# Who fetches the second tile's rows, and when the expert tables are made, in a decoder layer with routed experts

## The diff under test

SyncE's `halves_of_ring` fetches the two halves of tile 0 of each two-expert step; a new `second_rows` in ScalarE's program fetches those of tile 1, ahead of the hidden copy of step i-2 and the weight copies of step i. The second table is made after step 2 of the first ring, and no longer before it; it is turned after TensorE's third step. The third table is made in the second ring, and no longer between the two, and the first two rings are otherwise unchanged.

```diff
@@ SyncE
             def halves_of_ring(m):
                 for k in range(XRING):
-                    r = entries(sp, half_rows, (m * XRING + k - NFULL) * 4, 4, NE * SEG - HR)
+                    r = entries(sp, half_rows, (m * XRING + k - NFULL) * 4, 2, NE * SEG - HR)
                     w(sp, y_sent[k], m * 32)
-                    for j in range(2):
-                        for h in range(2):
-                            sp.dma_start(xg[k][h * HR:h * HR + HR, j, :], rows_dram[bass.ds(r[2 * j + h], HR), :])\
-                                .then_inc(xg_in[k], 16)
+                    for h in range(2):
+                        sp.dma_start(xg[k][h * HR:h * HR + HR, 0, :], rows_dram[bass.ds(r[h], HR), :]).then_inc(xg_in[k], 16)
@@ TensorE
-            turn_rows(0, 0)
-            pe.wait_ge(table_step, FULL_STEPS + SECOND_STEPS)
-            turn_table(FULL)
-            for s in range(1, XRING + 2):
+            for s in range(XRING + 2):
                 tiles(s, 0, XRING)
-            pe.wait_ge(table_step, FULL_STEPS + SECOND_STEPS + TABLE_STEPS)
-            turn_table(NHALF)
+                if s == 3:
+                    pe.wait_ge(table_step, FULL_STEPS + SECOND_STEPS)
+                    turn_table(FULL)
             for s in range(XRING, NFULL + 2):
                 tiles(s, XRING, NFULL)
+                if s == XRING + 4:
+                    pe.wait_ge(table_step, FULL_STEPS + SECOND_STEPS + TABLE_STEPS)
+                    turn_table(NHALF)
@@ ScalarE
             w(act, tables, 3)
+            w(act, scattered_last, 16 * TB * TOPK)
...
+            def second_rows(m, k):
+                r = entries(act, half_rows, (m * XRING + k - NFULL) * 4 + 2, 2, NE * SEG - HR)
+                w(act, y_sent[k], m * 32)
+                for h in range(2):
+                    act.dma_start(xg[k][h * HR:h * HR + HR, 1, :], rows_dram[bass.ds(r[h], HR), :]).then_inc(xg_in[k], 16)
...
             for k in range(XRING):
+                second_rows(2, k)
                 if k >= 2:
                     keep_hidden(2, k - 2)
                 second_weights(2, k)
             with act.Fori(3, NP2 // XRING) as m:
                 for k in range(XRING):
+                    second_rows(m, k)
                     keep_hidden(m if k >= 2 else m - 1, (k - 2) % XRING)
                     second_weights(m, k)
@@ VectorE
             rows(B - 1)
-            second_table()
...
-            turned_rows(0, 0)
-            keep_table(1, FULL)
-            for k in range(1, XRING):
+            for k in range(XRING):
                 tiles(0, k, 0, XRING)
+                if k == 2:
+                    second_table()
+                if k == 3:
+                    keep_table(1, FULL)
             for k in range(2):
                 tiles(1, k, 0, XRING)
-            half_table()
-            keep_halves()
             for k in range(XRING):
                 tiles(1, k, XRING, NFULL)
+                if k == 3:
+                    half_table()
+                if k == 4:
+                    keep_halves()
```

## What the kernel has to compute

```python
xt = x.reshape(-1, D)                                   # 2048 rows of 256
gates = jax.nn.sigmoid(jnp.einsum('nd,ed->ne', xt, expert_sel))
sel_val, sel_idx = jax.lax.top_k(gates, N_HEADS)        # 4 of 32 experts
gate_full = zeros.at[rows, sel_idx].set(sel_val)
scores = jax.nn.relu(jnp.einsum('nd,edf->nef', xt, keys))   # 256 -> 128
scores = scores * gate_full[:, :, None]
out = jnp.einsum('nef,efv->nv', scores, values)             # 128 -> 256
```

## The kernel as it stood

| | |
|---|---|
| median of 3 runs | 441.31 us (441.03 to 444.86) |
| the profiled execution | 441.39 us, span 439.3 us, mean granted clock 0.916 |
| busy, share of span | PE 80%, DVE 65%, ACT 54%, POOL 48% |
| chain that ended last | PE 34%, issue 17%, DVE 15%, SyncE's queue 14% (L471 alone 12%), POOL 12% |
| third table's chain on VectorE | 296.49 to 300.01 us, kept at 300.90 us |
| one step's four weight copies on ScalarE | 303.81 to 305.15 us |
| one send on GpSimd, start to start | 1.29 us, two in a step |
| 336 to 388 us | PE busy 45.25 of 52.00, granted clock 1.00; ACT 27.54 |

### One profiled run, no edit

The page is one execution under the profiler, slowest core; times in us unless marked ns, Lnnn a source line. Parts: engine busy times, 40 slices in busy tenths (PEclk is TensorE's granted clock), DMA queues, the critical chain, the costliest instruction groups (busy, mean ns, idle before and its releaser), DMA issues.

```text
span 439.3 us, 11660 instructions
## 1 busy us (share of the span) xinstructions
PE 350.2 (80%) x3528; PEld 267.0 (61%) x3529; DVE 285.0 (65%) x844; ACT 236.0 (54%) x902; POOL 211.8 (48%) x242
## 2 busy tenths in 40 slices
PE   5799999999999999999898755896989888982000
PEld 3666766687787777777675532886967555660000
DVE  3335553478788787878877677686866555661596
ACT  2263675487776868778674222362646444550035
POOL 7222222133664747557475554675776755655000
PEclk9989999999999999999987986798999999997555
DMA  6411525025355354634553215655563555542994
GB/s 180 125 49 20 154 71 140 30 75 151 114 146 169 96 168 132 165 99 117 170 153 117 86 61 145 190 172 183 154 196 88 148 146 155 153 133 87 404 392 143
DMA packets 58546, 62.34 MB, mean 142 GB/s; under 512 B 16024, under 2 KB 51182, under 8 KB 58507
## 3 DMA queue, kind: packets, MB, share of 16 engines
q1 hardware_dynamic: 51595, 44.37, 35.3%
q0 software_dynamic: 6912, 17.49, 11.1%
HBM read 33.83 MB, written 25.26 MB: 135 GB/s over the span
## 4 chain that ended last, share of the span: by engine, by line
PE 34%; issue 17%; DVE 15%; SPq 14%; POOL 12%; DMA 4%; ACT 2%; POOLq 1%; ACTq 0%; DVEq 0%
SPq L471 12%; POOL pb L563 6%; POOL rows L574 6%; PE bank_m L697 4%; PE bank_t L740 3%; PE bank_s L730 3%; PE bank_m L706 3%; PE bank_o L757 2%; SPq L316 2%; PE bank_m L689 2%; PE bank_m L1022 2%; PE bank_t L1012 1%; DMA keys_sb<-parts 1%; PE bank_s L1001 1%; DVE st L1837 1%
## 5 line engine op out<-in xcount | busy, mean ns | idle before, releaser
L563 POOL TENSOR_TENSOR pb<-pb,rs 128x512 f32<-128x512 f32 (+1 forms) x64 | 59.7, 933 | 113.1 <-DVE rs L1380 112.9
L1134 ACT ACTIVATE pb<-bank_s,mx 128x128 f32<-128x128 f32 (+1 forms) x256 | 87.0, 354 | 16.9 <-DVE mx L1373 16.3
L574 POOL DMA_INDIRECT rows<-xs,slot x56 | 55.5, 992 | 24.1 <-issue 13.9
L1143 ACT ACTIVATE pt<-bank_t 128x512 f32<-128x512 f32 (+1 forms) x64 | 38.4, 600 | 40.0 <-PE bank_t L740 39.8
L1134 ACT ACTIVATION_READ_ACCUMULATOR pb<-bank_s,mx 128x1 f32 x256 | 52.9, 207 | 0.0
L740 PE MATMUL bank_t<-ident,pb 128*128 128x128 f32 (+1 forms) x256 | 41.3, 285 | 5.9 <-POOL pb L563 4.4
L1373 DVE TENSOR_REDUCE mx<-bank_s 128x4 f32<-128x512 f32 (+1 forms) x64 | 38.7, 606 | 5.2 <-PE bank_s L730 5.2
L615 POOL DMA_INDIRECT parts<-qx,xs x34 | 33.5, 984 | 16.1 <-issue 8.5
L740 PEld LDWEIGHTS bank_t<-ident,pb 128*128 128x128 f32 (+1 forms) x256 | 27.8, 136 | 13.7 <-issue 5.9
L697 PE MATMUL bank_m<-xt,wqkv_sb 128*128 128x256 f32 x128 | 34.5, 417 | 1.8 <-ACT xt L1147 1.0
L730 PE MATMUL bank_s<-kt,qx 64*128 64x128 f32 (+1 forms) x512 | 35.6, 278 | 0.3 <-DMA qx<-qt 0.3
(11 more groups left out here) (263 smaller groups left out, 863.7 us busy)
## 6 DMA issues: line engine op xcount, KB each, us to landing
rows<-pad_rows SPq DMA_DIRECT2D x8, 516.0 KB, 6.8
keys_sb<-in_L_ffn_keys SPq DMA_DIRECT2D x16, 256.0 KB, 3.3
values_sb<-in_L_ffn_values SPq DMA_DIRECT2D x8, 512.0 KB, 5.7
keys_sb<-parts SPq DMA_DIRECT2D x8, 512.0 KB, 6.7
values_sb<-parts SPq DMA_DIRECT2D x8, 512.0 KB, 12.8
xs<-rows SPq DMA_DIRECT2D x48, 64.5 KB
xs<-rows SPq DMA_DIRECT2D x16, 129.0 KB
xf<-in_x SPq DMA_DIRECT2D x8, 256.0 KB, 2.8
```

Source lines behind the costliest of these rows:

```text
L563: pool.tensor_tensor(out=p3, in0=p3, in1=rs[u][:].unsqueeze(2).broadcast_to([P, GP, kw]), op=ALU.mult)\
L574: pool.indirect_dma_start(rows_dram, bass.IndirectOffsetOnAxis(ap=slot_of(b)[:, n:n + 1], axis=0), xs_of(b)[:, t, k, :], None).then_inc(la ...
L1134: ins = act.activation(pb[u][:, f], bank_s[u][:, f], ACT.Exp, bias=mx[u][:, a:a + 1], accum_out=rsum[u][:, a:a + 1])
L1143: act.activation(pt[g % 2][0:kw, :], bank_t[0:kw, :], ACT.Copy).then_inc(pt_done, 1)
```

## Measured

New time over old: 1.0649, so slower.

The changed kernel takes 471.61 us (median; 466.7 to 473.47) against 442.69 us for the kernel before on the same occasions: ratio 1.0649, 95% interval 1.0597 to 1.0701. It is slower by 6.5%. The profiled execution has a span of 470.4 us against 439.3 us, 31.1 us more.

What follows compares the result with a forecast made beforehand. SyncE's queue was taken to bound the two-expert steps before, a loop through ScalarE's program after. 441.3 us plus 26 for the loop minus 3 for the tables gave 464, rounded up to 466 for the clock; range 450 to 478.

Steps and rivals of the forecast that it cites:

- The trip around: Two-expert steps: from rows of step i-1 to those of step i+1 takes 8.7 us, about 4.35 us a step.
- The clock: TensorE's clock may fall in the longer gaps: a few us more, the sum of 464 rounded up to 466 us.
- the loop: Fetches behind ScalarE's copies wait on earlier rows: 4.35 instead of 3.2 us a step, 26 us over 23 intervals.
- ScalarE would have 3.5 us of work a step, more than the 3.2 it replaces: Two-expert steps: copies, two fetch issues and register loads on ScalarE total about 3.5 us a step, against 3.2 before.
- SyncE's queue sets the pace: Last 24 steps, before the change: SyncE's four row fetches a step set the pace, 3.2 us a step.
- the way to the other side: ScalarE issues fetches early under running copies; steps fall to GpSimd's two sends, about 2.6 us, near 427 us; faster: chance 0.08.
- The tables: Moving the third table into the ring removes ScalarE's drain, about 3 us gained; the second stops VectorE as long later.

## Looking back

### Why the prediction was right, and where its steps missed

The prediction was 466 us, range 450 to 478, and the kernel took 471.61 us. **The cause of the loss is an order of instructions that closes a loop.** ScalarE runs its program in order. The fetch of the second tile of step i+1 was put behind the weight copies of step i; these stand behind the hidden copy of step i-2 (ScalarE's copy of its turned hidden values), and this needs the pass of TensorE's program that starts by turning the rows of step i-1. So TensorE could turn the rows of two steps only once per trip around: pass, hidden copy, weight copies, issue, landing. In the two-expert steps its waits for rows rose from 3.5 to 24.4 us, and a step from 3.21 to 4.58 us. With the same fetches on the same queue one step earlier in the program, the kernel took 440.21 us, ratio 0.9968 (0.9942 to 0.9993), and the loss was gone; with the fetches moved and everything else left alone it took 473.51 us.

**The trip around.** Foretold: 8.7 us over two steps, 4.35 a step. At full clock the trace of the changed kernel shows one trip of 8.10 us: 3.41 us from the start of turning (405.34) to the end of the hidden copy (408.75), 2.0 us to the end of the weight copies (410.77), 0.44 us to the second issue (411.21), 2.10 us to landing and 0.1 us to the matmul (413.44). The second issue and the landing were oversized (0.85 and 2.59 foretold). Over the last seven intervals, steps 32 to 39, all at full clock, a step took 4.21 us.

**The clock.** Nearly two us were set aside for it. In the first 14 intervals from step 18 on (66.62 us) the granted clock was 0.85 of full and a step took 4.76 us; against 4.21 us at full clock that is 7.6 us more. Most of it is the clock's, as far as can be argued: in the 21 intervals from step 18 to step 39 the same matmuls kept TensorE busy 10.6 us longer than before. But one landing of 4.04 us, some 1.8 us above the others, is in it too, and no run held the clock fixed. This is the mis-sized term. For the 23 intervals from step 16 to step 39 the loop was priced at 26 us, 28 with the clock; they grew by 31.7 us: 3.0 up to step 18 and 28.65 behind it, where 21.0 are the trip at full clock (21 x 1.00) and 7.6 the slower part. In all the change cost 28.9 us (442.69 to 471.61) and not the 24.7 foretold. That it came so close is in part luck: a shorter trip made up for some of the costlier clock.

The price shows most where the fetch was put behind the hidden copy, so that the trip spans one step: that kernel took 569.46 us, in the one run made, with the granted clock at 0.64 while TensorE was busy 105 of 188.56 us. The clock has two levels, 1.2 and 2.4 GHz, and the eight products of a step with the values took 1.71 us at the lower and 0.86 us at the higher. In those 14 intervals of the changed kernel it fell five times, each time late in a gap of 1.7 to 2.6 us in TensorE's work or in the pass behind it (the passes from 334.53, 351.86, 361.75, 376.94 and 386.46 us). A gap was not enough: those of 1.96 us before 343.72 and of 2.35 us before 371.30 had no fall behind them. The Trainium skill ("TensorE: Matmul & The Clock Gate", Part 1: The HAM clock gate) says that the slow level is the default and that activity releases it; the trace agrees in that each of the five returns to full clock came while TensorE was busy.

**"ScalarE would have 3.5 us of work a step, more than the 3.2 it replaces".** This step failed. From the start of one hidden copy (332.88 us in the changed kernel) to the end of the fetches behind the next weight copies (335.66) is 2.8 us: the first issue starts at 334.54, while the last weight copy still runs until 334.91.

```profile
332.88 0.38 ACT L1288 ACTIVATE ht<-bank_o 128x256 f32<-128x256 f32 x1 [0.89 <-PE bank_o L1049]
...
334.51 0.40 ACT L1265 ACTIVATE xf<-values_sb 128x256 f32 x1
334.54 1.12 ACTq L1294 DMA_DIRECT2D xs<-rows  x2
```

With one step of lead, ScalarE carried all of it at 3.20 us a step, and at 2.70 us in the shortest. In the changed kernel work on ScalarE was no part of the loss.

**"SyncE's queue sets the pace".** This failed in part. In the kernel before SyncE issued 96 fetches at 3.2 us a step and stood on the chain of waits for them, yet TensorE waited for rows only 3.5 us in steps 18 to 39 and was busy 59.16 of 67.46 us. With SyncE's issues halved and no loop, a step still took 3.20 us, with TensorE busy 59.38 of 67.21 us: steps of 2.70 us in which it has no gap, and at every fourth a longer one, as the one of 4.13 us with 1.22 us put down to "issue". Two engines kept nearly the same pace, and the chain named one of them. For the same reason the way to the other side that was foretold, down to GpSimd's 2.6 us a step and 427 us, was not there: TensorE's own 3.2 us came first, and what the change could win was at most the 3.5 us of waiting. It won less: with one step of lead the kernel took 440.21 us, with the tables moved and all fetches left on SyncE's queue 440.87 us, a difference within the noise. The Trainium skill ("DMA: Bandwidth & Descriptors", Issuing engines are not separate DMA queues) says that starting DMAs from several engines saves only the time that the sequencer takes to start them; those two runs agree.

**The tables.** Foretold: about 3 us given back. With the tables alone moved the kernel took 440.87 us, ratio 0.9978 (0.9942 to 1.0015), about 1 us and not to be told from nothing. ScalarE's gap between the rings shrank from 8.42 to 3.12 us, but VectorE's chain for the table, 3.6 us (305.54 to 309.09; the prediction had it at 4.3), now interrupts the second ring, where ScalarE stands idle for 3.62 us: 6.74 us in all, 1.7 less than before. The second table likewise interrupts the first ring, where TensorE's turnings lie 5.6 us apart (278.81 to 284.40) against 2.2 us at the ring's end.

### What to carry to other kernels

Before a DMA is moved to the queue of a computing engine, write down what stands ahead of it in that engine's program and what each of these waits for; if one of them follows the arrival of an earlier tile, divide the length of the trip by the number of steps it spans, and compare that with the step time. One step of lead in the program cost nothing here and was worth 31 us. Relieving a queue on the chain of waits can win at most what its consumer waits for it, here 3.5 us, and less if another engine keeps nearly the same pace; and a trip that opens gaps in TensorE's work has to be summed at both clock levels.

### What was not expected of the hardware

On the chain of the changed kernel most fetches landed 2.1 to 2.3 us after their issue, but a few took 4.0 to 4.1 us, here and with one step of lead alike. First from the changed kernel, then from the one with a step of lead:

```profile
321.44 4.11 DMA wqkv_sb<-rows
```

```profile
325.45 4.02 DMA wqkv_sb<-rows
```

Both are at the start of the two-expert steps, and the first of them is, against a landing of 2.2, some 1.9 us of the 3.03 that the changed kernel loses between steps 16 and 18. Another, of 4.04 us at 372.77 in the changed kernel, is not at a start. What held them was not looked for. And a fetch issued from ScalarE's queue starts 0.37 us before the activation ahead of it ends (334.54 against 334.91 us): it waits for its turn in the program, not for the copies ahead of it to end.
